# Two of the four weighings of a scan round on VectorE in every fourth round, as one operation

## The chip, the cores and the metric

The kernel runs on one core of a Trainium2 chip. The metric is the device time of one execution in microseconds (us), the median of several executions. The engines are TensorE (PE in the profile, its weight loads PEld), VectorE (DVE), ScalarE (ACT), GpSimd (POOL) and SyncE (SP), which issues the transfers. They run side by side, each through its own list of instructions in order, and wait for each other by semaphores.

## The reference

The reference is a two-layer decoder on 8 sequences of 128 positions and 512 features; each of its six sublayers is added to its input and layer-normed. The change lies in the first sublayer, a selective state-space scan over 1024 channels with 16 states each:

```python
def step(state, inp):
    dt_t, B_t, C_t, u_t = inp
    dA = jnp.exp(dt_t[..., None] * A)
    state = state * dA + (dt_t * u_t)[..., None] * B_t[:, None, :]
    y = jnp.einsum('bdn,bn->bd', state, C_t)
    return (state, y)
...
y = ys.transpose(1, 0, 2) + x * D
y = y * jax.nn.silu(gate)
return y @ W_out.T
```

For every channel and each of the 16 states, the state decays by exp(dt * A), takes in dt * u * B, and is weighed by C; the sum over the 16 states is y. C depends on the sequence, the position and the state, but not on the channel.

## The kernel before

All is float32. The 1024 channels are 8 tiles of 128 partitions, the 8 sequences are two halves of 4 (HB); 4 sequences of 128 positions are 512 columns. A unit of the scan is one state of one channel tile of one half. A round k handles two such units, e = 0 and 1 (two neighbouring channel tiles, the same state): there are NR = 128 rounds, 16 states (NS) for each of 8 pairs of channel tiles.

In a round, each engine has a part:

- ScalarE computes the decays of a unit (`decay`, line 1038: one exponential over 508 columns into PSUM, called twice a round for the round ahead), and weighs the turned states (`weigh`, line 1058). All of its operations go through one helper, line 915.
- GpSimd multiplies dt * u by B (line 1337), 1024 columns, two states at a time.
- VectorE runs the recurrence as one scan operation over the 512 columns of a unit (`scan`, line 1595, recorded at line 1601), two a round.
- TensorE turns each scanned unit, so that positions lie on the partitions (`turn_state`, line 547, four transposes a unit, recorded at line 554), into a PSUM tile `hT`. With positions on the partitions C is one value per partition for each sequence, and weighing is a multiplication by it. `hT` has two parts, c = 0 for the first two sequences and c = 1 for the last two, each of one PSUM bank. Then TensorE turns the weighed states back and sums them over the states in PSUM (`sum_state`, line 559, eight operations, recorded at line 568, one round behind).

A round's four weighings, one for each sequence, each of 256 columns (two channel tiles), write `hTs`, which has two slots. They are ScalarE's, except that in some rounds the two of part c = 1 are VectorE's. `by_dve(k, c)` (line 363) says in which, and `weighed(k, c)` (line 367) gives TensorE the semaphore and the count to wait for: `h_act` counts ScalarE's parts, `h_dve` VectorE's. VectorE's weighing of round k - 1 stands between the two scans of round k:

```python
scan(2 * k)
if k and by_dve(k - 1, 1):
    weigh(k - 1)
...
scan(2 * k + 1)
```

ScalarE's order is the two decays of round k + 1, then its weighings of round k. It can be at most three units ahead of the scans with the decays (`dA` has three slots).

Other work joins some rounds. At the second round of a pair of channel tiles (k % 16 == 1, from 17 on) VectorE multiplies the finished sums of the pair before by the gate (`finish_y`, line 1604, two operations recorded at line 1606), also between the two scans. After its weighings of the rounds with k % 16 == 2, from 18 on, ScalarE writes two skip weights (`skip_of`, line 1051, 128 columns each), which TensorE multiplies by u in the sums of states 4 and 6 (line 574). From round 86 (OUT_AT) TensorE also does a step of the output projection in eight of ten rounds (line 579), and VectorE the layer norm of a finished sequence: `ln_a` behind the second scan of rounds 95, 105, 115, 125 (lines 1502 to 1506), `ln_b` behind that of 103, 113, 123 (line 1510).

Of the kernel before, what the change touches and what calls it, by code (L numbers as in the profile page):

```python
# [11 lines left out]
ALU = mybir.AluOpType  # L12
# [3 lines left out]
P = 128  # L16
# [4 lines left out]
HB = B // 2  # L21
# [3 lines left out]
NS = 16  # L25
NG = 2
GS = NS // NG
MP = MD // 2
# [101 lines left out]
def decoder_kernel(nc, xT, xtok, ctxT, ctxtok, par, rows, four, win, wx, wdt, wout, qw, sc, ze,  # L130
                   loraA, loraBT, dwin, dw1, dw2, dwout, wq, wk, wv, wo, ra, bwT, out):
    scratch = nc.dram_tensor("bc_scratch", [2, NS, HT], F32, kind="Internal").ap()
    with ExitStack() as ctx:
        def sb(name, shape, dt=F32):
            return ctx.enter_context(nc.sbuf_tensor(name, shape, dt))
# [25 lines left out]
        def part(at, size, parts=P):  # L161
            return arena[0:parts, int(at * KB):int(at * KB) + size]
# [45 lines left out]
        hT = psum[:, 3 * HT:5 * HT].rearrange("p (c b e d) -> p c b e d", c=2, b=2, e=2)  # L208
# [4 lines left out]
        hTs = part(56, 2 * HB * 2 * P).rearrange("p (s b e d) -> p s b e d", s=2, b=HB, e=2)  # L213
# [12 lines left out]
        ssmC = sb("ssmC", [P, 2, HB, NS])  # L226
# [97 lines left out]
        S = type("S", (), ls)  # L324
# [37 lines left out]

        def by_dve(k, c):

            return c == 1 and k % 8 == 3

        def weighed(k, c):

            if by_dve(k, c):
                return S.h_dve, k // 8 + 1  # L370
            return S.h_act, 2 * k - (k + 4) // 8 + c + 1

        def routed_at(s):
            at = s - ROUTED_FROM
# [99 lines left out]
        def _(pe):  # L474
# [72 lines left out]
            def turn_state(k, e):  # L547

                pe.wait_ge(S.scan_done, 2 * k + e + 1)
                for c in range(2):  # L550
                    if k and e == 0:
                        pe.wait_ge(*weighed(k - 1, c))
                    for b in range(2 * c, 2 * c + 2):
                        last = nc.tensor.transpose(hT[:, c, b % 2, e, :], hst[:, (2 * k + e) % 4, b * L:(b + 1) * L],  # L554
                                                   ident)
                    if e or c:
                        last.then_inc(S.h_turned, 1)

            def sum_state(k):

                n, i = k % NS, k // NS * 2
                if n == 0 and i >= 2:
                    pe.wait_ge(S.y_done, i)
                for b in range(HB):
                    if b % 2 == 0:
                        pe.wait_ge(*weighed(k, b // 2))
                    for e in range(2):
                        last = mm(bank[6 + e][:, b * L:(b + 1) * L], hTs[:, k % 2, b, e, :], ident,  # L568
                                  start=(n == 0 and b == 0), stop=(n == NS - 1 and b == HB - 1), is_transpose=True)
                last.then_inc(S.ysum, 1)  # L570
                if n in (4, 6):
                    e = (n - 4) // 2
                    pe.wait_ge(S.skip_done, i + e + 1)
                    mm(bank[6 + e][:, :], skip[:, e, :], u[:, i + e, :],
                       start=False, stop=False).then_inc(S.skip_used, 1)
# [337 lines left out]
        def _(act):  # L913
# [144 lines left out]
            def weigh(k):  # L1058

                for c in range(2):  # L1060
                    if by_dve(k, c):
                        continue
                    act.wait_ge(S.h_turned, 3 * k + 2 + c)
                    if k >= 2 and c == 0:
                        act.wait_ge(S.ysum, k - 1)
                    for b in range(2 * c, 2 * c + 2):
                        last = av(hTs[:, k % 2, b, :, :], hT[:, c, b % 2, :, :], ACT.Identity,
                                  scale=ssmC[:, k // (MP * NS), b, k % NS:k % NS + 1])
                    last.then_inc(S.h_act, 1)
# [371 lines left out]
        def _(dve):  # L1441
            v = nc.vector
# [143 lines left out]
            def weigh(k):  # L1586

                dve.wait_ge(S.h_turned, 3 * k + 3)
                dve.wait_ge(S.ysum, k - 1)
                for b in range(2, HB):  # L1590
                    last = v.tensor_scalar(hTs[:, k % 2, b, :, :], hT[:, 1, b % 2, :, :],
                                           ssmC[:, k // (MP * NS), b, k % NS:k % NS + 1], None, ALU.mult)
                last.then_inc(S.h_dve, 1)

            def scan(i):
                k, e = i // 2, i % 2
# [50 lines left out]
            for k in range(NR):  # L1647
                j, n = k // NS, k % NS
# [3 lines that stand above are left out]
                if n == 1 and j >= 1:  # L1652
                    finish_y(2 * j - 2)
                    finish_y(2 * j - 1)
                scan(2 * k + 1)
                if k >= OUT_AT + 9 and (k - OUT_AT - 9) % 10 == 0:
                    ln_a(0, (k - OUT_AT - 9) // 10, bank[5][:, :], S.wout_done, (k - OUT_AT - 9) // 10 + 1)
                if k >= OUT_AT + 17 and (k - OUT_AT - 17) % 10 == 0:
                    ln_b(0, (k - OUT_AT - 17) // 10)
# [224 lines left out]
            for s in range(SLOTS):  # L1884
# [8 lines left out]
                if 4 <= s < NU * HB + 4:  # L1893
                    r = s - 4
                    rv, rb = r // HB, r % HB
                    if rv % NKV == NKV - 1:
                        b = (rv // NKV) * HB + rb
# [79 lines left out]
```

## Time and profile before

| what | value |
|---|---|
| median of 3 runs | 1437.17 us (1436.67 to 1437.81) |
| the profiled execution, its own time | 1434.82 us |
| its span, first to last instruction | 1433.0 us |
| the stage of the scan, first scan to last gating | 133.67 to 512.2 us |
| mean granted TensorE clock | 0.971 |

The span is of one execution, taken by the hardware profiler; times in the rows count from its start. The recorded time of an instruction is longer than the step to the next on the same engine, as neighbours overlap a little: costs are read from start to start. On VectorE and ScalarE "idle before" is the time in which the engine had nothing at work, and the name behind the arrow is what ended it.

### The profile page before, as it was taken

How to read it: one execution, taken by the hardware profiler on the slowest of the kernel's cores; microseconds unless marked ns; L12 is line 12 of the kernel's file. 1: busy time of each engine (PE TensorE's matmuls, PEld its weight loads, DVE VectorE, ACT ScalarE, POOL GpSimd, SP SyncE). 2: the span in 40 equal slices, each digit the busy share in tenths (PEclk: the TensorE clock that was granted, in tenths of full speed). 3: DMA queues.
4: the chain of work that ended last, by engine and by line, in shares of the span. 5: the costliest groups of instructions: out<-in, count | busy, mean ns of one | idle time of the engine just before them, and what ended most of it. 6: DMA issues, size and time to landing. Idle time of an engine off the chain costs nothing.

```text
span 1433.0 us, 18318 instructions
## 1 busy us (share of the span) xinstructions
PE 1298.1 (91%) x6432; PEld 934.6 (65%) x6432; DVE 924.2 (64%) x1690; ACT 742.5 (52%) x1438; POOL 646.5 (45%) x471
## 2 busy tenths in 40 slices
PE   7996888788889888889999997999999899999996
PEld 5875666566666644444655553787887787887874
DVE  4775888888889865886544435544444465555566
ACT  5588998999988821221222221544444344444341
POOL 4039988898878602214611102633333344333321
PEclk9997999999999999999999996999999999999998
DMA  5002200130000051002000000321221122121110
GB/s 172 8 25 88 89 1 1 38 140 1 1 1 0 14 159 74 15 1 96 1 29 16 0 15 23 102 77 65 74 69 64 59 74 75 61 72 59 52 52 30
DMA packets 29642, 71.46 MB, mean 50 GB/s; under 512 B 3408, under 2 KB 3664, under 8 KB 27632
## 3 DMA queue, kind: packets, MB, share of 16 engines
q1 hardware_dynamic: 29552, 70.30, 14.6%
q8 instruction: 52, 0.85, 0.3%
q14 instruction: 38, 0.31, 0.1%
HBM read 68.12 MB, written 2.16 MB: 49 GB/s over the span
## 4 chain that ended last, share of the span: by engine, by line
PE 66%; ACT 15%; DVE 12%; issue 5%; POOL 2%; DMA 1%; SPq 1%; DVEq 0%; POOLq 0%; ACTq 0%
PE psum L479 9%; PE psum L481 9%; PE psum L480 9%; ACT arena L915 9%; ACT psum L915 5%; PE psum L863 4%; PE psum L554 4%; PE psum L733 4%; PE psum L890 4%; PE psum L727 3%; DVE arena L1601 3%; PE psum L568 2%; PE psum L579 2%; PE psum L644 2%; PE psum L882 2%
## 5 line engine op out<-in xcount | busy, mean ns | idle before, releaser
L1601 DVE TENSOR_TENSOR_SCAN arena<-psum,arena 128x512 f32<-128x512 f32 x256 | 298.4, 1208 | 59.2 <-ACT psum L915 59.2
L1337 POOL TENSOR_TENSOR arena<-arena 128x1024 f32<-128x1024 f32 x128 | 300.4, 2367 | 51.0 <-DVE arena L1601 50.2
L1273 POOL TENSOR_TENSOR w_split<-arena,w_split 128x512 fp32r<-128x512 f32 x128 | 167.9, 1330 | 310.7 <-ACT w_split L915 310.6
L554 PE MATMUL psum<-prm,arena 128*128 128x128 f32 x1024 | 168.1, 292 | 70.7 <-DVE arena L1601 38.6
L915 ACT ACTIVATE arena<-psum,ssmC 128x256 f32<-128x256 f32 x480 | 193.5, 515 | 38.5 <-PE psum L554 38.3
L554 PEld LDWEIGHTS psum<-prm,arena 128*128 128x128 f32 x1024 | 116.7, 146 | 138.2 <-DVE arena L1601 66.5
L915 ACT ACTIVATE arena<-psum 128x512 f32<-128x512 f32 (+2 forms) x164 | 92.1, 573 | 182.8 <-PE psum L733 53.7
L915 ACT ACTIVATE arena<-arena 128x512 f32<-128x512 f32 (+2 forms) x86 | 64.1, 749 | 224.5 <-DVE arena L1840 223.6
L915 ACT ACTIVATE psum<-arena,amat 128x508 f32<-128x508 f32 x256 | 173.9, 748 | 0.7 <-DVE arena L1601 0.5
L915 ACT ACTIVATE arena<-psum,prm 128x512 f32<-128x512 f32 (+1 forms) x130 | 90.4, 707 | 140.3 <-PE psum L481 75.8
L568 PE MATMUL psum<-prm,arena 128*128 128x128 f32 x1024 | 139.0, 280 | 0.1
L479 PE MATMUL psum<-w_split,o_split 128*128 128x512 f32 x256 | 125.3, 489 | 0.0
L568 PEld LDWEIGHTS psum<-prm,arena 128*128 128x128 f32 x1024 | 121.4, 145 | 0.4 <-ACT arena L915 0.3
L479 PE MATMUL psum<-x_split,w_split 128*128 128x512 f32 x256 | 107.1, 419 | 2.3 <-DVE x_split L1857 1.4
L1257 POOL TENSOR_TENSOR lnrs<-lnve,halfneg 128x1 f32<-128x1 f32 x48 | 29.2, 609 | 177.2 <-DVE lnve L1506 177.2
L1864 DVE SCALAR_TENSOR_TENSOR o_split<-psum,prm,o_split 128x512 fp32r<-128x512 f32 x64 | 48.0, 750 | 86.4 <-ACT o_split L915 86.4
L481 PE MATMUL psum<-x_split,w_split 128*128 128x512 f32 x256 | 101.6, 397 | 0.0
L480 PE MATMUL psum<-x_split,w_split 128*128 128x512 f32 x256 | 101.3, 396 | 0.0
L481 PE MATMUL psum<-w_split,o_split 128*128 128x512 f32 x256 | 100.1, 391 | 0.0
L480 PE MATMUL psum<-w_split,o_split 128*128 128x512 f32 x256 | 99.8, 390 | 0.0
L1837 DVE TENSOR_REDUCE amax<-psum 128x4 f32<-128x512 f32 x64 | 44.0, 688 | 57.1 <-PE psum L863 56.9
L1417 POOL TENSOR_TENSOR drs<-dve_,halfneg 128x4 f32<-128x4 f32 x18 | 20.0, 1113 | 134.6 <-DVE dve_ L1767 134.5
(225 smaller groups left out, 2414.6 us busy)
## 6 DMA issues: line engine op xcount, KB each, us to landing
arena<-wq SPq DMA_DIRECT2D x64, 256.0 KB, 2.5
arena<-wo SPq DMA_DIRECT2D x64, 256.0 KB, 2.9
arena<-bc_scratch SPq DMA_DIRECT2D x8, 1024.0 KB, 4.6
arena<-win SPq DMA_DIRECT2D x16, 256.0 KB, 4.0
arena<-xT SPq DMA_DIRECT2D x8, 256.0 KB, 5.6
x_tok<-xtok SPq DMA_DIRECT2D x1, 2048.0 KB, 10.6
arena<-wout SPq DMA_DIRECT2D x8, 256.0 KB, 5.3
arena<-ctxtok SPq DMA_DIRECT2D x1, 2048.0 KB, 8.0
```

What stands on the lines that cost most here:

```text
L479: mm(o, l[0], r[0], start=start, stop=False)
L480: mm(o, l[0], r[1], start=False, stop=False)
L481: return mm(o, l[1], r[0], start=False, stop=stop)
L554: last = nc.tensor.transpose(hT[:, c, b % 2, e, :], hst[:, (2 * k + e) % 4, b * L:(b + 1) * L], ident)
L568: last = mm(bank[6 + e][:, b * L:(b + 1) * L], hTs[:, k % 2, b, e, :], ident, start=(n == 0 and b == 0), stop=(n == NS - 1 and b == HB - 1 ...
L733: last = mm(o, ctxT_sb[:, k, b * L:(b + 1) * L], wv_sb[:, k, c * 512:(c + 1) * 512], start=(k == 0), stop=(k == KD - 1))
L863: last = mm(bank[1][:, j * P:(j + 1) * P], qT[:, v % 2, j, b * L:(b + 1) * L], KT[:, v % NKV, gb * L:(gb + 1) * L], start=True, stop=True)
L890: mm(bank[3][:, :], V[:, (rv // NKV) * HB + rb, (rv % NKV) * P:(rv % NKV + 1) * P], pT[:, r % 2, :], start=True, stop=True).then_inc(S.av_ ...
L915: return nc.scalar.activation(o, i, f, **k)
L1273: gp.tensor_tensor(out_, whole, hi.bitcast(F32), ALU.subtract).then_inc(done, 1)
L1337: gp.tensor_tensor(bu[:, i % 4, :, :], dtu[:, (2 * j + e) % 4, :].unsqueeze(1).to_broadcast([P, NG, HT]), Brep[:, q * NG:(q + 1) * NG, :], ...
L1601: v.tensor_tensor_scan(hst[:, i % 4, :], dA[:, i % 3, :], bu[:, (k // NG * 2 + e) % 4, k % NG, :], 0.0, ALU.mult, ALU.add).then_inc(S.scan ...
```

## The change

VectorE takes the two weighings of part c = 1 in the rounds with k % 4 == 2 instead of those with k % 8 == 3: 32 rounds of the 128 instead of 16. It does them as one multiplication of two tensors, with C repeated along the 256 columns of each sequence, where it had one multiplication by a value per partition for each of the two. The counts that TensorE waits for follow.

```diff
--- before.py
+++ after.py
@@ -362,13 +362,13 @@
 
         def by_dve(k, c):
 
-            return c == 1 and k % 8 == 3
+            return c == 1 and k % 4 == 2
 
         def weighed(k, c):
 
             if by_dve(k, c):
-                return S.h_dve, k // 8 + 1
-            return S.h_act, 2 * k - (k + 4) // 8 + c + 1
+                return S.h_dve, k // 4 + 1
+            return S.h_act, 2 * k - (k + 1) // 4 + c + 1
 
         def routed_at(s):
             at = s - ROUTED_FROM
@@ -1587,10 +1587,9 @@
 
                 dve.wait_ge(S.h_turned, 3 * k + 3)
                 dve.wait_ge(S.ysum, k - 1)
-                for b in range(2, HB):
-                    last = v.tensor_scalar(hTs[:, k % 2, b, :, :], hT[:, 1, b % 2, :, :],
-                                           ssmC[:, k // (MP * NS), b, k % NS:k % NS + 1], None, ALU.mult)
-                last.then_inc(S.h_dve, 1)
+                cn = ssmC[:, k // (MP * NS), 2:HB, k % NS:k % NS + 1].to_broadcast([P, 2, 2 * P])
+                v.tensor_tensor(hTs[:, k % 2, 2:HB, :, :].rearrange("p b e d -> p b (e d)"),
+                                hT[:, 1, :, :, :].rearrange("p b e d -> p b (e d)"), cn, ALU.mult).then_inc(S.h_dve, 1)
 
             def scan(i):
                 k, e = i // 2, i % 2
```

## Rows read from the trace of the kernel before

**Rows 1.** The page: engine, busy us, share of the span, instructions.

```profile
PE 1298.1 (91%) x6432; PEld 934.6 (65%) x6432; DVE 924.2 (64%) x1690; ACT 742.5 (52%) x1438; POOL 646.5 (45%) x471
```

**Rows 2.** Windows: stretch, length, busy us (instructions), granted clock, DMA share, GB/s.

```profile
133.67:511.00 377.33, 318.00 (x2144) 247.99 (x2144) 327.90 (x321) 337.38 (x749) 314.64 (x146) 0.96 0.09 34
150.72:166.75 16.03, 14.23 (x102) 10.82 (x101) 14.02 (x12) 16.03 (x37) 16.03 (x9) 1.00 0.16 65
166.75:172.58 5.83, 4.52 (x35) 3.47 (x34) 5.35 (x7) 4.70 (x11) 5.05 (x3) 1.00 0.00 0
```

**Rows 3.** Timeline of ScalarE: start, length, engine and line, operation, count, idle before.

```profile
164.43 1.71 ACT L915 ACTIVATE arena<-psum,ssmC 128x256 f32<-128x256 f32 x4
165.85 1.47 ACT L915 ACTIVATE psum<-arena,amat 128x508 f32<-128x508 f32 x2
167.07 1.01 ACT L915 ACTIVATE arena<-psum,ssmC 128x256 f32<-128x256 f32 x2
167.79 1.48 ACT L915 ACTIVATE psum<-arena,amat 128x508 f32<-128x508 f32 x2
170.40 1.56 ACT L915 ACTIVATE arena<-psum,ssmC 128x256 f32<-128x256 f32 x4 [1.13 <-PE psum L554]
```

**Rows 4.** Chain that ended last in 166 to 176 us: start, length, what.

```profile
167.89 0.85 DVE arena L1591 x2
...
169.88 0.04 issue
...
171.84 1.31 ACT psum L915 x2
```

**Rows 5.** Timeline of VectorE, rounds 12 to 20.

```profile
166.75 1.22 DVE L1601 TENSOR_TENSOR_SCAN arena<-psum,arena 128x512 f32<-128x512 f32 x1 [0.34 <-ACT psum L915]
...
168.66 3.44 DVE L1601 TENSOR_TENSOR_SCAN arena<-psum,arena 128x512 f32<-128x512 f32 x3
172.58 2.34 DVE L1601 TENSOR_TENSOR_SCAN arena<-psum,arena 128x512 f32<-128x512 f32 x2 [0.48 <-ACT psum L915]
...
180.59 1.22 DVE L1601 TENSOR_TENSOR_SCAN arena<-psum,arena 128x512 f32<-128x512 f32 x1 [0.33 <-ACT psum L915]
181.88 1.29 DVE L1606 TENSOR_TENSOR arena<-psum,arena 128x512 f32<-128x512 f32 x2
183.09 3.44 DVE L1601 TENSOR_TENSOR_SCAN arena<-psum,arena 128x512 f32<-128x512 f32 x3
187.01 2.34 DVE L1601 TENSOR_TENSOR_SCAN arena<-psum,arena 128x512 f32<-128x512 f32 x2 [0.48 <-ACT psum L915]
190.26 1.22 DVE L1601 TENSOR_TENSOR_SCAN arena<-psum,arena 128x512 f32<-128x512 f32 x1 [0.91 <-ACT psum L915]
```

**Rows 6.** Groups of VectorE: line, operation, shapes, count, busy us, mean ns, idle before.

```profile
L1601 DVE TENSOR_TENSOR_SCAN arena<-psum,arena 128x512 f32<-128x512 f32 x256 | 298.4, 1208 | 59.2 <-ACT psum L915 59.2
...
L1840 DVE TENSOR_TENSOR arena<-psum,amax 128x512 f32<-128x512 f32 x64 | 44.2, 691 | 2.2
```

**Rows 7.** Timeline of VectorE, late in the stage.

```profile
405.77 2.34 DVE L1601 TENSOR_TENSOR_SCAN arena<-psum,arena 128x512 f32<-128x512 f32 x2 [0.33 <-ACT psum L915]
...
409.78 3.45 DVE L1601 TENSOR_TENSOR_SCAN arena<-psum,arena 128x512 f32<-128x512 f32 x3
...
463.66 0.52 DVE L1510 TENSOR_SCALAR x_tok<-x_tok,lnmv,lnrs 128x512 f32<-128x512 f32 x1
```

**Rows 8.** Timeline of TensorE, rounds 101 to 103.

```profile
427.52 1.04 PE L554 MATMUL psum<-prm,arena 128*128 128x128 f32 x8
...
430.99 1.04 PE L554 MATMUL psum<-prm,arena 128*128 128x128 f32 x8
...
433.60 1.04 PE L554 MATMUL psum<-prm,arena 128*128 128x128 f32 x8
```

**Rows 9.** Windows of TensorE alone: stretch, busy us, granted clock, DMA share, GB/s.

```profile
192.00:196.00 4.00, 3.14 (x16) 0.69 0.00 0
...
472.00:476.00 4.00, 2.98 (x15) 0.67 0.00 0
```

## The prediction

> **What bounds the kernel now.** I read the page first, then narrowed to the scan stage. On the page TensorE is busy 91% of the span and ScalarE 52% [rows 1], which would make ScalarE's load of no interest; but these are averages over stages. The windows of the scan stage (133.67 to 511.00 us, 377.33 us long) show ScalarE busy for 337.38 us, VectorE for 327.90 and TensorE for 318.00. Cut finer, the six quiet rounds from 150.72 to 166.75 show ScalarE busy for 16.03 of 16.03 us [rows 2]. So a quiet round takes 16.03 / 6 = 2.67 us and ScalarE sets it. The rows of ScalarE say how: from the first weighing, 164.43, to the first decay, 165.85, is 1.42 us for four weighings (0.355 each), from there to 167.07 is 1.22 us for two decays [rows 3]; 1.42 + 1.22 = 2.64.
>
> The same windows show what a round with VectorE weighings does today: 166.75 to 172.58 is 5.83 us for two rounds, where two quiet ones take 5.34, and ScalarE is busy for only 4.70 of them. ScalarE was relieved of two weighings (it goes from weighing to decay in 167.07 to 167.79, 0.72 us, instead of 1.42) and then stood idle for 1.13 us, waiting for TensorE's transposes [rows 3]. The relief bought nothing; the pair of rounds is 0.49 us longer than if nothing had been moved.
>
> The chain shows why [rows 4]: weighing on VectorE, then the second scan, then two transposes, then ScalarE. VectorE weighs between the two scans of a round, so the second scan, and all that hangs on it, is late. Step by step from the first scan's start at 166.75 [rows 4, 5]: 1.14 us to the weighings (167.89); 0.77 for the two of them (scan again at 168.66); 1.22 for the second scan and the start of the chain's transposes behind it (169.88 in the chain); 0.52 to the first ScalarE weighing (170.40); 1.44 for four weighings (decay at 171.84); 0.74 until the decay releases the next scan (172.58). Sum 5.83. Without anything between the scans this chain would be 5.06, and ScalarE's own 5.34 hides it: 0.28 us of slack. So D us of VectorE work between two scans should cost D - 0.28, whatever ScalarE is relieved of.
>
> A second kind of round tests that law. Where the gating products (line 1606) stand between the scans, the second scan starts 183.09 - 180.59 - 1.14 = 1.36 us late, and the pair of rounds from 180.59 ends at 187.01, 6.42 us on [rows 5]. 1.36 - 0.28 = 1.08, and 6.42 - 5.34 = 1.08. ScalarE does all four weighings there, and the law holds all the same: ScalarE's load is not in it.
>
> **The change part by part.**
>
> *Weighings removed.* In the 16 rounds with k % 8 == 3 the old moved weighings go: 16 x 0.49 = -7.84 us.
>
> *Weighings added.* 32 new ones, each one tensor-tensor multiplication over 512 columns, PSUM times a broadcast from SBUF. The trace has no such instruction on this tile. The nearest rows: the two gating products, also PSUM by SBUF over 512 columns, in this same stage with every other engine at work, take 183.09 - 181.88 = 1.21 us, 0.605 each [rows 5]; the record of the two is 1.29, so one alone is recorded 0.08 longer than its step, at 0.685. Line 1840, which reads PSUM and a value repeated along the columns, is recorded as 691 ns [rows 6]: repeating costs 6 ns. Bounds: above, the two pieces of today, 0.77. Below, far off, a one-source operation of the same columns over SBUF, recorded at 0.52 [rows 7], which makes a step of 0.44 us. I take 0.605, since two rows with the same kind of operands say so. Each new round pair then costs 0.605 - 0.28 = 0.325: 32 x 0.325 = +10.40 us. Spacing of four rounds instead of eight is enough: after 172.58 the rounds are back at 2.67, (180.59 - 172.58) / 3 [rows 5].
>
> The Trainium skill, page "VectorE: DVE Perf Modes", section on the TRN2 errata, prices a PSUM-to-SBUF operation at 120 cycles plus one per column, an estimate of 658 ns for 512; by that the new round would cost 0.05 us more and the whole change some 1.6 us more, still inside what can be told from no change. The row, 605 ns from one start to the next, decides here.
>
> *The skip weights.* In rounds 18, 34, ... 114 ScalarE also writes two skip weights after its weighings, and the next decays, so round 19 and its like, take 190.26 - 187.01 = 3.25 us instead of 2.67: 0.58 each [rows 5]. The new placing (k % 4 == 2) weighs round 18 on VectorE in exactly this round 19. ScalarE then has from T + 0.32 (T the first scan) two weighings (0.72), the skip weights (0.58), two decays (1.22) and is free at T + 2.84, while the transposes it needs come at T + 1.14 + 0.605 + 1.22 + 0.52 = T + 3.48. The skip weights fall into the wait and cost nothing; the cover is 0.64 us and if it were gone they would cost their 0.58 again. Six rounds (19, 35, 51, 67, 83, 99): 6 x 0.58 = -3.48 us. The seventh, 115, is no gain: layer-norm work on VectorE sets that round.
>
> *Rounds where VectorE is the bound.* Round 95 has the statistics of a layer norm behind its scans: it runs from 405.77 to 409.78, 4.01 us, and VectorE goes on from there with no idle time [rows 7]. A weighing there costs its whole 0.605, so 0.28 more than counted; the same in 115, and in 127, the last, which ScalarE no longer covers. 3 x 0.28 = +0.84 us.
>
> *Rounds where TensorE is the bound.* From round 86 TensorE also does output projections, and where the skip product comes too (rounds 101 and 117 among them) its round lasts 3.47 us, from the transposes at 427.52 to those at 430.99, with no idle time; the next, to 433.60, has none either [rows 8]. So TensorE comes to round 103 behind VectorE, and a weighing there, and in 119, lies under TensorE's own delay: 2 x -0.325 = -0.65 us.
>
> *Nothing:* the semaphore counts are renumbered, none is added; ScalarE's time saved (32 x 0.72 instead of 16 x 0.72) goes into its wait in the same round; GpSimd, at work for 314.64 of 377.33 us [rows 2], keeps ahead, since all of the scans' 59.2 us of waiting ends on ScalarE [rows 6]. No DMA moves.
>
> Sum: -7.84 + 10.40 - 3.48 + 0.84 - 0.65 = -0.73 us. The profiled execution took 1434.82 us (span 1433.0 and 1.8 around it), so 1434.1; the runs' median is 2.35 higher, 1437.17, and 1437.17 - 0.73 = 1436.4 us. What a measurement here can tell from no change is 0.2%, 2.9 us.
>
> **The rivals.**
>
> *ScalarE's relief pays.* ScalarE is the full engine, and 16 more pairs of weighings taken off it are 16 x 0.72 = 11.5 us: 1425.7. For it: 16.03 of 16.03 [rows 2]. Against it: the 1.13 us of idle time that follows each relief now [rows 3]. It would need the second scan to start on time. The Trainium skill, page "ScalarE: Activation LUTs", rules for kernel authors, says to multiply on VectorE rather than ScalarE, and per operation the rows agree (0.605 against 0.72); that the operation lies between two scans isn't in such a comparison. Chance 0.08.
>
> *The new operation is no quicker than the two it replaces.* At D = 0.77 each costs 0.49: 32 x 0.49 - 7.84 - 3.48 + 0.84 - 0.98 = +4.2, so 1441.4: slower. It decides from D = 0.605 + (2.87 + 0.73) / 30 = 0.725. For it: no row has this tile's shape, 2 by 256 columns. Against it: line 1840 [rows 6]. Chance 0.11.
>
> *The skip weights stay on the path.* If the decays behind them are late for the next scans after all, -3.48 is lost: +2.75, 1439.9. Against it the 0.64 us of cover. Chance 0.08.
>
> *The clock falls in the wrong rounds.* In six windows of the stage, the first from 192 to 196 us (granted 0.69), the last from 472 to 476 (0.67) [rows 9], TensorE is at its lower level, 1.2 GHz, for part of the time. The 0.52 us from the scan's end to ScalarE would about double there, and twice as many rounds now have it on the path. If all six fell on such a round where none does now: 6 x 0.52 = 3.1, 1439.5. They could as well fall in better places than now. Chance 0.07.
>
> **How the numbers follow.** The forecast has 0.66: 1436.4, itself good to about 2 us (D from 0.56 to 0.67 is 1.5 to 2 us over 30 rounds). The range reaches up to nearly the full price of 0.77 and down to a weak form of the first rival, 1433.5 to 1440.8. Faster by over 0.2% (below 1434.3): the first rival's 0.08, 0.02 of the clock's and 0.03 of the forecast's lower tail, 0.13. Slower (above 1440.0): 0.10 of the second, 0.03 of the third, 0.03 of the clock and 0.03 of the tail, 0.19. Same: 0.68.
>
> **What would show it.** A tensor-tensor group of 32 on VectorE, near 690 ns, with the next scan 0.605 us after its start. Quiet pairs of rounds with a weighing of 5.66 us instead of 5.83. No round of 3.25 us alone before a weighing; in round 19 and its like 5.66 too, with ScalarE idle for some 0.4 us against about 0.97 in the others. ScalarE busy about 11.5 us less in the stage and waiting for transposes about as much more; the stage 376 to 378 us long. It is wrong if the operation steps at over 0.7 us, if round pairs with a weighing are 5.34 us or shorter (then ScalarE's relief pays), or if the stage keeps its length and the time changes elsewhere.

## The result and the profile after

The changed kernel is faster: 1430.88 us median of 6 runs (1430.01 to 1433.61) against 1437.14 us (1436.67 to 1438.62), a ratio of 0.9957 (0.9945 to 0.9970). I had forecast 1436.4 us and no change that can be told, with a range from 1433.5; the time lies below the range. On another chip the same two kernels later gave 1432.28 against 1437.22 us, 0.9969 (0.9955 to 0.9984).

| profiled executions | before | before, second | after | after, second | after, third |
|---|---|---|---|---|---|
| start to the first scan | 133.67 | 135.44 | 135.75 | 133.51 | 137.13 |
| the scan stage, first scan to the start of the last gating | 377.33 | 377.92 | 373.12 | 373.44 | 373.19 |
| from there to the convolution scans of the second layer | 205.33 | 205.36 | 203.21 | 204.06 | 209.53 |
| span | 1433.0 | 1435.3 | 1430.0 | 1428.6 | 1436.6 |
| mean granted clock | 0.971 | 0.970 | 0.974 | 0.973 | 0.969 |

The scan stage is 3.9 to 4.8 us shorter in every pair; my terms gave 0.7. What precedes it and what follows it changes by several microseconds from one execution to the next.

The windows of the changed kernel (columns as in [rows 2], the engines in the order of [rows 1]; the whole stage, two quiet rounds, a pair of rounds with a weighing) show that ScalarE's load isn't where the gain is: a quiet round still takes 2.67 us with ScalarE busy throughout, and a pair with a weighing 5.65, with ScalarE busy for 4.70.

```profile
135.75:508.87 373.12, 314.74 (x2144) 242.16 (x2144) 332.21 (x321) 327.11 (x717) 314.72 (x146) 0.97 0.09 34
160.50:165.85 5.35, 4.66 (x37) 3.62 (x36) 4.67 (x4) 5.35 (x13) 5.35 (x4) 1.00 0.00 2
165.85:171.50 5.65, 4.50 (x35) 3.47 (x34) 5.17 (x6) 4.70 (x11) 5.65 (x3) 1.00 0.01 3
```

VectorE's timeline, to be read against [rows 5]: a pair of rounds with a weighing (165.85), the rounds with the gating (182.49), and the round with the skip weights, which is now one with a weighing (188.85). The step of the new operation is 167.57 - 166.99 = 0.58 us. The pair with the gating is 188.85 - 182.49 = 6.36 us, the pair with skip weights and weighing 194.50 - 188.85 = 5.65, where before a round of 3.25 came first and a pair of 5.83 behind it.

```profile
165.85 1.22 DVE L1600 TENSOR_TENSOR_SCAN arena<-psum,arena 128x512 f32<-128x512 f32 x1 [0.34 <-ACT psum L915]
166.99 0.67 DVE L1591 TENSOR_TENSOR arena<-psum,ssmC 128x512 f32<-128x512 f32 x1
167.57 3.44 DVE L1600 TENSOR_TENSOR_SCAN arena<-psum,arena 128x512 f32<-128x512 f32 x3
171.50 2.34 DVE L1600 TENSOR_TENSOR_SCAN arena<-psum,arena 128x512 f32<-128x512 f32 x2 [0.48 <-ACT psum L915]
...
182.49 1.22 DVE L1600 TENSOR_TENSOR_SCAN arena<-psum,arena 128x512 f32<-128x512 f32 x1 [0.48 <-ACT psum L915]
...
188.85 1.22 DVE L1600 TENSOR_TENSOR_SCAN arena<-psum,arena 128x512 f32<-128x512 f32 x1 [0.49 <-ACT psum L915]
...
194.50 2.34 DVE L1600 TENSOR_TENSOR_SCAN arena<-psum,arena 128x512 f32<-128x512 f32 x2 [0.48 <-ACT psum L915]
```

ScalarE's timeline, against [rows 3]: its wait for the transposes is 0.95 us in the quiet pair, and 0.37 behind the skip weights, which are written at 190.05 inside what would have been wait.

```profile
167.00 1.37 ACT L915 ACTIVATE psum<-arena,amat 128x508 f32<-128x508 f32 x2
169.31 1.57 ACT L915 ACTIVATE arena<-psum,ssmC 128x256 f32<-128x256 f32 x4 [0.95 <-PE psum L554]
...
190.05 0.71 ACT L915 ACTIVATE row<-prm 128x128 f32<-128x128 f32 x2
190.64 1.31 ACT L915 ACTIVATE psum<-arena,amat 128x508 f32<-128x508 f32 x2
192.32 1.57 ACT L915 ACTIVATE arena<-psum,ssmC 128x256 f32<-128x256 f32 x4 [0.37 <-PE psum L554]
```

The chain from 165 to 176 us is that of [rows 4], weighing, second scan, transposes, ScalarE, 0.19 us shorter at the weighing.

```profile
166.99 0.67 DVE arena L1591
167.66 1.14 DVE arena L1600
168.79 0.04 issue
168.84 0.45 PE psum L554 x2
169.29 0.02 issue
169.31 1.57 ACT arena L915 x4
```

And the group of the new operation, columns as in [rows 6]: recorded at 669 ns, below the 685 of the gating and the 691 of line 1840.

```profile
L1591 DVE TENSOR_TENSOR arena<-psum,ssmC 128x512 f32<-128x512 f32 x32 | 21.4, 669 | 0.6 <-PE psum L554 0.5
```

The last view in this section is TensorE's clock. The windows of TensorE alone (stretch, length, busy, granted clock, DMA share, GB/s) over rounds 4 to 84, the same work in each: first of before, then of after.

```profile
144.90:374.01 229.11, 187.80 (x1307) 0.97 0.11 42
```

```profile
146.70:372.01 225.31, 183.54 (x1300) 0.99 0.11 43
```

In these 80 rounds TensorE stood at its lower level in four places before and in one after; such a place is called a fall below, and the whole stage has six before and three after. That is a difference between the kernels that my sum had no term for.

### The profile page after: what moved, and what is told of

The parts are those of the page before. It is cut to its first block, busy times and chain, and to the rows that moved or that the text cites. A ratio compares the mean times of both kernels' runs of the same rounds, so it can differ in the third digit from the quotient of the medians.

```text
span 1430.0 us, 18302 instructions
## 1 busy us (share of the span) xinstructions
PE 1295.9 (91%) x6432; PEld 930.9 (65%) x6432; DVE 928.5 (65%) x1690; ACT 732.8 (51%) x1406; POOL 646.9 (45%) x471
## 4 chain that ended last, share of the span: by engine, by line
PE 67%; DVE 13%; ACT 10%; issue 5%; POOL 3%; DMA 1%; SPq 1%; DVEq 0%; POOLq 0%; ACTq 0%
PE psum L479 9%; PE psum L481 9%; PE psum L480 9%; ACT arena L915 7%; DVE arena L1600 4%; PE psum L554 4%; PE psum L863 4%; PE psum L733 4%; PE psum L890 4%; PE psum L579 3%; PE psum L727 3%; ACT psum L915 3%; PE psum L644 2%; PE psum L882 2%; PE psum L568 2%
## 5 line engine op out<-in xcount | busy, mean ns | idle before, releaser
L554 PE MATMUL psum<-prm,arena 128*128 128x128 f32 x1024 | 165.9, 287 | 69.8 <-DVE arena L1600 45.5
L554 PEld LDWEIGHTS psum<-prm,arena 128*128 128x128 f32 x1024 | 113.2, 143 | 139.8 <-DVE arena L1600 70.2
L915 ACT ACTIVATE arena<-psum,ssmC 128x256 f32<-128x256 f32 x448 | 179.7, 494 | 44.7 <-PE psum L554 44.7
L915 ACT ACTIVATE psum<-arena,amat 128x508 f32<-128x508 f32 x256 | 170.8, 725 | 0.6 <-DVE arena L1600 0.5
L568 PE MATMUL psum<-prm,arena 128*128 128x128 f32 x1024 | 136.3, 276 | 0.1
L568 PEld LDWEIGHTS psum<-prm,arena 128*128 128x128 f32 x1024 | 118.8, 142 | 0.4 <-ACT arena L915 0.3
```

What stands on the lines that cost most here:

```text
L915: return nc.scalar.activation(o, i, f, **k)
```

## The experiments

Two theories were set against each other. The round theory is the prediction's law: VectorE work of D us between the two scans of a round costs the pair of rounds D - 0.28, and ScalarE's relief pays nothing; what it leaves over is the clock's. The relief theory takes the result at its word: 16 more reliefs of ScalarE, 6.3 us.

**Placing alone.** The changed placing in the kernel before, with its two operations of 256 columns; the counts in `weighed` follow, here and below.

```diff
-            return c == 1 and k % 8 == 3
+            return c == 1 and k % 4 == 2
```

> The new placing alone (32 rounds, k % 4 == 2), each weighing still two operations of 256 columns. Round theory (VectorE work of D us between the two scans costs the pair of rounds D - 0.28, and ScalarE's relief pays nothing): a pair with a weighing is 5.83 us, as before the change, instead of 5.65; 30 such pairs by 0.165 make it some 5 us slower than the changed kernel, about 1436, while the rounds with skip weights stay covered. Relief theory (each two weighings taken off ScalarE pay, by the result 6.3 / 16 = 0.39 us): the operation's own length doesn't matter, about 1431, as the changed kernel.

Measured: 1435.77 against 1436.26 us, 1.0006 (0.9992 to 1.0021). A pair with a weighing takes 169.60 - 163.76 = 5.84 us on VectorE's timeline of this kernel. The pair is 0.19 us longer than the changed kernel's 5.65, as the operation's step is (0.77 instead of 0.58). The operation's length decides what a moved weighing costs, so the relief theory falls.

```profile
163.76 1.22 DVE L1601 TENSOR_TENSOR_SCAN arena<-psum,arena 128x512 f32<-128x512 f32 x1 [0.33 <-ACT psum L915]
164.90 0.85 DVE L1591 TENSOR_SCALAR arena<-psum,ssmC 128x256 f32<-128x256 f32 x2
165.67 3.44 DVE L1601 TENSOR_TENSOR_SCAN arena<-psum,arena 128x512 f32<-128x512 f32 x3
169.60 2.34 DVE L1601 TENSOR_TENSOR_SCAN arena<-psum,arena 128x512 f32<-128x512 f32 x2 [0.48 <-ACT psum L915]
```

**No weighing moved.** From the changed kernel, as are the next two.

```diff
-            return c == 1 and k % 4 == 2
+            return c == 1 and False
```

> No weighing on VectorE at all, all four on ScalarE in every round. Round theory: the 16 weighings of before cost 16 x 0.49 = 7.8 us, so about 1429.3, down to 1427 if fewer stretches of the scan stage fall to TensorE's lower clock than the six of before; the skip rounds still stand out at 3.25 us. Relief theory: 16 reliefs fewer than before, 6.3 us slower than it, about 1443.

Measured: 1426.44 us, 0.9930 (0.9915 to 0.9944): 9.8 us faster than before and faster than the change. ScalarE with all the weighings waits 18.1 us for transposes in the stage; with 16 pairs taken off it waited 38.3, with 32 pairs 44.7. The same line of the waits (who waits for whom, us in total, times, longest) in the kernels with none moved and as changed:

```profile
ACT arena L915 <- PE psum L554: 18.1, 21, 1.8
```

```profile
ACT arena L915 <- PE psum L554: 44.7, 53, 2.1
```

**Only in the rounds with skip weights.**

```diff
-            return c == 1 and k % 4 == 2
+            return c == 1 and k % 16 == 2
```

> VectorE weighs only in the eight rounds with k % 16 == 2, those behind which ScalarE writes skip weights, as one operation. Round theory: -7.8 for the old weighings, 8 x 0.32 = +2.6 for the new, -3.5 for the six skip writings covered: -8.7, about 1428.4, and down to 1426 if the clock falls less often than before. Relief theory: 8 reliefs fewer than before, about 1440.

Measured: 1425.00 us, 0.9925 (0.9912 to 0.9938), 11.3 us faster than before, where the round theory gave 8.7, and some 10 with fewer falls. But the clock fell in the stage as often as before, six times, so that a lower count of slow rounds isn't what keeps it up.

**Placed so that nothing is covered.**

```diff
-            return c == 1 and k % 4 == 2
+            return c == 1 and k % 4 == 3 and k < NR - 1
```

> As many weighings as in the change, save the last (31), as one operation, but in the rounds with k % 4 == 3, so that none falls in with the skip weights: the rounds 17 (gating), 19 (skip weights) and 20 (weighing) are slow one after the other, as before the change. Round theory: -7.8 + 31 x 0.32 = +2.1 and no skip writing covered, about 1439, with the clock falling in the scan stage about six times, as before, if it is this row of slow rounds that goes ahead of its falls. Relief theory: 15 reliefs more than before, about 1431.

Measured: 1439.18 us, 1.0022 (1.0010 to 1.0035): the round theory's number, slower than before with 31 reliefs, one fewer than the change. VectorE's timeline shows why: the round with the skip weights (190.15 to 193.40, 3.25) and the pair with the weighing (193.40 to 199.05, 5.65) stand one after the other again. My guess on the clock was wrong here: gating, skip weights and weighing are slow rounds in a row, and it fell only in some of those rows.

```profile
190.15 2.34 DVE L1600 TENSOR_TENSOR_SCAN arena<-psum,arena 128x512 f32<-128x512 f32 x2 [0.48 <-ACT psum L915]
193.40 1.22 DVE L1600 TENSOR_TENSOR_SCAN arena<-psum,arena 128x512 f32<-128x512 f32 x1 [0.92 <-ACT psum L915]
...
199.05 1.22 DVE L1600 TENSOR_TENSOR_SCAN arena<-psum,arena 128x512 f32<-128x512 f32 x1 [0.48 <-ACT psum L915]
```

**TensorE kept busy, in the kernel before and in the changed one.** The added transposes are work that nothing reads.

```diff
                 if k:
                     sum_state(k - 1)
+                if 0 < k < OUT_AT - 1 and k % NS not in (5, 7):
+                    for b in range(4):
+                        nc.tensor.transpose(bank[5][:, b * L:(b + 1) * L], ident, ident)
```

> The kernel before, with four more transposes of a constant in TensorE's idle time of each round from 1 to 84 (save the two of sixteen that already hold a skip product), into a PSUM bank that is free there; nothing reads them. Clock theory (the part of the gain that the round theory leaves out is TensorE's clock, which falls in the scan stage behind rounds in which TensorE has little to do): with TensorE kept busy its falls between rounds 5 and 85, five in the profile of before, go away, and with them about 0.74 + 0.49 + 0.75 + 0.31 + 0.7 = 3 us: about 1433.5, at a mean clock of some 0.975. Rival (the falls come by chance and what is missing lies in the rounds): as many falls, and the time of before, 1436.3, or longer if the transposes are in the way.

> The changed kernel with the same filling of TensorE. Clock theory: it has one fall between rounds 5 and 85 in its profile, 0.3 us, so 1430 to 1431, as without. Rival: no change either; if the transposes are in the way it is slower by some microseconds, as the kernel before would be.

Measured: before filled 1437.66 against 1437.22 us, 0.9995 (0.9980 to 1.0010); after filled 1432.79 us, 0.9974 (0.9962 to 0.9986). By the medians the rival wins: no gain, and the two filled kernels still differ by 4.87 us. The profile says otherwise for the stage. Rounds 4 to 84 as above, first of a profile of the filled kernel before, then of the filled changed one:

```profile
146.44:373.41 226.97, 201.50 (x1587) 1.00 0.12 43
```

```profile
148.01:372.87 224.86, 199.83 (x1580) 1.00 0.12 43
```

With TensorE busier the clock stands at 2.4 GHz throughout, and the kernel before is 229.11 - 226.97 = 2.1 us shorter over these rounds, with every round otherwise the same. That leaves 226.97 - 224.86 = 2.1 us between the two kernels that is the rounds' own. The Trainium skill, page "TensorE: Matmul & The Clock Gate", section on the clock gate, says that the lower clock is the default and activity of the engine releases it; these rows agree (0.97 to 1.00).

**The operation alone.** The old placing with one operation of 512 columns, from the changed kernel.

```diff
-            return c == 1 and k % 4 == 2
+            return c == 1 and k % 8 == 3
```

> The 16 old weighings, k % 8 == 3, each as one operation of 512 elements. Round theory: 16 x -0.18 = -2.9, so 1433.4 against 1436.3, with the skip rounds at 3.25 us and the falls of the clock about as many as before. Relief theory: no change.

Measured: 1431.66 against 1437.22 us, 0.9965 (0.9949 to 0.9981), 5.6 us faster where the rounds give 2.9. Its profile shows one fall in the scan stage behind round 4 (before: six), with the same rows of slow rounds. So fewer falls can come with the shorter operation, without the new placing. This is one profile, of one of its shortest executions (1428.37 us), and the number of falls didn't follow any order of slow rounds that I could name.

**The change again.**

> The changed kernel once more, on the chip of these runs, for its falls of the clock: clock theory, few in the scan stage again (one to three, mean clock about 0.975 against 0.971 of before) and 1430.5 to 1431.5; by chance, the number may be that of before, six, and the time then about 1434.

Measured: 1432.28 us, 0.9969 (0.9955 to 0.9984), 12 runs from 1428.45 to 1437.58 at mean clocks from 0.978 to 0.968: the time follows the clock, by 1 us or so for each 0.001. The stage was 373.44 us long, with five falls, more than I had expected. One of them cost 1.45 us, as round 108 took 4.25 us instead of the 2.80 of the first profile, which has none there. So the number of falls doesn't say what they cost.

**Past both kernels.** None moved, and ScalarE's skip weights two rounds earlier, where it waits because of the gating; then also the gating behind the second scan.

```diff
-                if k % NS == 2 and k >= NS:
+                if k % NS == 0 and k >= NS:
```

```diff
+                scan(2 * k + 1)
                 if n == 1 and j >= 1:
                     finish_y(2 * j - 2)
                     finish_y(2 * j - 1)
-                scan(2 * k + 1)
```

> No weighing on VectorE, and ScalarE writes the skip weights two rounds earlier (k % 16 == 0), ahead of the wait that the gating between the scans causes. Round theory: ScalarE then is free at T + 0.32 + 1.44 + 0.58 + 1.22 = T + 3.56, the transposes come at T + 2.50 + 1.21 + 0.53 = T + 4.24, so the 3.5 us of the six skip rounds go on top of the 7.8 us of the weighings: -11.3, about 1426 by rounds, and 1422 to 1424 with the clock's share of the kernel without weighings. Rival (the skip weights only move): as the kernel without weighings, about 10 us under the one before, 1427.

> The same, with the two gating operations behind the second scan of their round instead of between the scans. Round theory: behind the second scan 1.21 us of VectorE work costs no more than 1.21 - 0.84 = 0.37 (0.84 is what the statistics of a layer norm, 1.75 us, leave of their length there), but ScalarE then has no wait for the skip weights, 0.58 at most: 1.08 to 0.58 in seven rounds, some 3.5 us under the kernel with the gating between. Rival (the sums of the next pair of tiles wait for the gating and hold the weighings): the same time or slower.

Measured: 1423.16 us, 0.9904 (0.9890 to 0.9919), and 1418.76 us, 0.9878 (0.9864 to 0.9892), against 1436.60 us: the fastest of all, 18 us under the kernel before, with nothing moved off the full engine. VectorE's timeline of the last shows the gating pair: 185.35 - 179.43 = 5.92 us where it was 6.42, that is 0.58 over two quiet rounds, the skip weights' own price, as worked out.

```profile
179.43 2.34 DVE L1600 TENSOR_TENSOR_SCAN arena<-psum,arena 128x512 f32<-128x512 f32 x2 [0.34 <-ACT psum L915]
181.68 1.26 DVE L1605 TENSOR_TENSOR arena<-psum,arena 128x512 f32<-128x512 f32 x2
182.86 2.33 DVE L1600 TENSOR_TENSOR_SCAN arena<-psum,arena 128x512 f32<-128x512 f32 x2
185.35 2.34 DVE L1600 TENSOR_TENSOR_SCAN arena<-psum,arena 128x512 f32<-128x512 f32 x2 [0.17 <-ACT psum L915]
```

**Where long executions lose their time.** Unchanged copies of the kernel before, of the filled one and of the changed one, for more profiles.

> The kernel before once more, for the places of TensorE's lower clock: clock theory, five to six falls in the scan stage again, in the same rounds; by chance, another number in other rounds.

> The kernel before with TensorE filled, once more: clock theory, no fall between rounds 5 and 85 again and a stage some 4 us shorter than before; where its runs were no faster, the falls must stand in other stages. By chance: falls in the scan stage.

> The kernel before with TensorE filled, a third profile. Clock theory: no fall between rounds 5 and 85, the stage to the last gating 373 us; if this execution is one of the long ones (1437 to 1440), its further falls stand in other stages, where each costs about 2 us. Rival: the long ones have the stage's 377 us and its falls again.

> The filled kernel, a fourth profile, with the expectations of the third: by the clock theory a stage of 373 us with no fall in rounds 5 to 85, by the rival 377 us where the execution is long.

> The filled kernel, a fifth profile, with the expectations of the third: by the clock theory a stage of 373 us with no fall in rounds 5 to 85, by the rival 377 us where the execution is long.

> The changed kernel, a third profile. Clock theory: the stage to the last gating about 373 us again, three to five falls in it, none of the rounds without a fall other than 2.67 us plus the round theory's terms; a long execution has its further falls in other stages. Rival: the stage's length changes with the execution by some 5 us.

Measured: before 1437.11 us, six falls in the scan stage, in the rounds of the first profile save one (82 instead of 66); filled 1428.95, 1430.82, 1438.97 and 1434.93; changed 1438.41. The five profiles of the filled kernel take 226.8 to 227.0 us over rounds 4 to 84, without a fall. The short and the long of them differ elsewhere. Windows of the scan stage and of the stage behind it, first of the third filled profile (1430.82 us), then of the fourth (1438.97), then of the third of the changed kernel (1438.41):

```profile
134.97:508.02 373.05, 330.16 (x2440) 0.99 0.09 34
...
508.02:711.29 203.27, 181.81 (x619) 0.98 0.16 49
```

```profile
135.74:511.85 376.11, 333.48 (x2440) 0.98 0.09 34
511.85:719.31 207.46, 185.35 (x619) 0.97 0.16 48
```

```profile
137.13:510.32 373.19, 315.83 (x2144) 0.97 0.09 34
510.32:719.85 209.53, 188.07 (x619) 0.95 0.16 47
```

The long filled one loses 3.1 us in the stage, 2.9 of it behind round 84, which the filling doesn't reach, and 4.2 us in the stage behind; the long changed one has the scan stage of the short ones and loses 6 us behind it, at a granted clock of 0.95. The stage behind is work that the change doesn't touch. Why its clock stays low for longer in one execution than in another is open; the median of a kernel takes in how often it does.

## Why the prediction was wrong, step by step

**What bounds the stage: right.** A quiet round is ScalarE's, a round with VectorE work between the scans is the chain's, and ScalarE's relief isn't in it. The kernel without relief took 1426.44, where the law gave 1429.3, and 1427 with fewer falls. The law's differences held, its totals did not: with the operations of before in the new places the second rival's sum gave 4.2 us more than before, and the kernel took 0.5 less, 4.7 below its sum, as the changed kernel lay 5.5 below its own. ScalarE was busy for 10.3 us less in the stage (337.38 to 327.11; 11.5 forecast) and waited 6.4 us more for transposes, as the stage itself became shorter.

**The weighings: right in kind, off in size.** Removed, 0.49 each, save two: in rounds 116 and 124, to which VectorE comes late from the layer norm, the old ones had cost their whole length (3.04 and 3.03 us where 2.25 is left), so taking them away gained 0.6 us more than counted. Added, 0.31 instead of 0.325, since the step was 0.58 instead of 0.605: -0.5 us over 32. By the Trainium skill's page "VectorE: DVE Perf Modes" (TRN2 errata) the estimate for 512 columns is 658 ns; the recorded 669 ns is near it, but the chain pays the step, 0.58, and the measurement decides.

**The skip weights: right.** Covered where they fall in with a weighing (0.37 us of wait left over, 0.4 forecast), uncovered where they don't (1439.18).

**The rounds of other work: mis-sized in part.** The gating pair came 0.06 shorter in its five quiet places (rounds 17 to 81), which I had at nothing: -0.3 us. The weighing in round 3 cost nothing, where 0.325 was counted, as TensorE at its lower clock sets that round. Round 95 cost its whole operation, as forecast. With these, rounds 4 to 84, at full clock in both kernels, differ by -2.1 us, where my terms for the same rounds (20 new weighings, 10 old, 5 skip rounds: 6.5 - 4.9 - 2.9) give -1.3. Over the whole stage the rounds came to some -2.5 us, as worked out next, where the sum had -0.73: the four misses named here and above (0.6, 0.5, 0.3 and 0.3) make up 1.7 of the 1.8. Behind round 84 smaller ones cancelled by luck: round 89, TensorE's, became 0.3 longer, and the weighing in round 123 cost nothing.

**The step that failed: the sum had no term for the clock.** Six falls were read in the trace and carried over as they stood; in the rivals they could only fall into better or worse rounds, and their worth was put at 3 us for the worse side alone. The runs showed that the falls themselves are part of what the kernel before pays: with TensorE filled, its stage is 373.05 to 373.09 us long in the three profiles without a fall between round 4 and the gating, instead of 377.33 and 377.92, 4.2 to 4.9 us. The change pays less of it: its three profiles have three, five and four falls in the stage. By the rows over rounds 4 to 84 the falls cost 2.14 before and 225.31 - 224.86 = 0.45 after. For the whole stage, the filled changed kernel is 373.05 us long with two falls behind round 84: round 97 takes 4.85 us instead of the 4.04 of before, and round 118, the first line here, 479.37 - 475.08 = 4.29 instead of 2.67.

```profile
475.08 2.34 DVE L1603 TENSOR_TENSOR_SCAN arena<-psum,arena 128x512 f32<-128x512 f32 x2 [0.48 <-ACT psum L918]
479.37 1.22 DVE L1603 TENSOR_TENSOR_SCAN arena<-psum,arena 128x512 f32<-128x512 f32 x1 [1.95 <-ACT psum L918]
```

Without these 2.4 us it would be 370.6, an estimate, against 373.1 before. So of the 4.2 us that the stage lost (377.33 to 373.12) some 2.5 are the rounds' and 1.7 the clock's. Why the clock falls less often in the changed kernel's rounds is open.

**Past the stage.** The medians differ by 6.26 and 4.94 us, the stages by 3.9 to 4.8. The second profile of before is of an execution at the median (1437.11 us). Against it the spans of the first two of the changed kernel are 5.3 and 6.7 us shorter, and the stage holds 4.8 and 4.5 us of that. The rest lies in stages that the change doesn't touch: 135.44 to 133.51 us ahead of the first scan in the second of them, and 205.36 to 203.21 behind the gating in the first, but 209.53 in the third of the changed kernel. This part is shown as a difference between executions, not as an effect of the change. Nor is the clock's 1.7 us shown as a part of the medians: with TensorE filled in both kernels their profiled stages are equally long (373.09 and 373.05), and the medians differ by 4.87 us all the same. Two of the five profiles of the filled kernel before had lost 1.6 and 3.1 us of the stage behind round 84.

**The first rival**, ScalarE's relief pays, would have given 1425.7, 5.2 us below the result where the forecast lay 5.5 above it, and is refuted all the same: without any relief the kernel takes 1426.44. The page "ScalarE: Activation LUTs" of the Trainium skill (rules for kernel authors: multiply on VectorE) ranks the two engines by their time per element; here the slower engine was the better place, as its operation lies off the chain.

## What to carry to other kernels

An engine that is busy all the time isn't relieved by handing work to a neighbour, if the neighbour does it ahead of what the busy engine waits for next: work out the chain through the moved operation, and compare its length with the full engine's round. Work that must be done between two steps of a chain costs its length less the slack; behind the second step, or in a wait that is there anyway, the same work costs less or nothing, and moving the skip weights and the gating there was worth more here (0.9930 to 0.9878 of the time before, some 7 us) than the change under study. And where TensorE idles for part of each round, count the stretches at its lower clock as a cost that can differ between two kernels, and between two executions of one: a range that leaves them out is too narrow.

## What the runs showed of the hardware

Four transposes of 128 by 128 in the idle time of TensorE's rounds kept its granted clock at 1.00 over 227 us, in five profiles of five, where it was 0.97 without them; they cost the rounds nothing. A multiplication of two tensors, PSUM by a value repeated from SBUF, took 0.58 us from start to start for 512 columns, less than the two gating products beside it (0.605) and than two multiplications of 256 columns by one value per partition (0.77).
